# Two attention layers in one pipeline: the norm moved between row maxima, the tails one step later, a new order of units

**Trace summary.** One profiled execution on the slowest core, in us unless ns is written; L12 is line 12 of the kernel. 1 busy time (PEld: TensorE's weight loads), 2 busy tenths in 40 slices (PEclk: granted clock), 3 DMA queues, 4 the chain that ended last, 5 costly groups with the idle time before them and its releaser, 6 DMA issues.

```text
span 400.1 us, 9415 instructions
## 1 busy us (share of the span) xinstructions
PE 308.4 (77%) x2848; PEld 207.0 (52%) x2848; DVE 314.0 (78%) x1176; ACT 195.9 (49%) x484; POOL 85.3 (21%) x164
## 2 busy tenths in 40 slices
PE   2228798998787979798888988887887785678773
PEld 1124555655455646566555655564654564556442
DVE  7366798998968789798988889869889868656564
ACT  2441454554544554564645555455555454444452
POOL 9910011010201012121212112112113122111123
PEclk9998999999989999999999999999999999888899
DMA  7167645355434435445353544533535533233200
GB/s 226 30 169 197 153 113 147 125 138 145 116 100 137 123 111 139 141 138 145 118 159 118 149 142 123 155 110 115 141 132 141 155 111 121 89 104 108 102 25 20
DMA packets 51699, 50.36 MB, mean 126 GB/s; under 512 B 6209, under 2 KB 45250, under 8 KB 51650
## 3 DMA queue, kind: packets, MB, share of 16 engines
q1 hardware_dynamic: 51650, 49.77, 43.7%
HBM read 3.61 MB, written 1.05 MB: 12 GB/s over the span
## 4 chain that ended last, share of the span: by engine, by line
DVE 32%; PE 28%; issue 18%; SPq 8%; POOL 6%; DMA 6%; ACT 1%; POOLq 0%; DVEq 0%; ACTq 0%
DVE negmax L594 11%; DMA spread<-packed 6%; PE o_bank L395 4%; SPq L946 4%; PE score L351 4%; PE qk_bank L317 4%; DVE xs L663 3%; DVE scaled L658 3%; PE attend L377 3%; DVE stats L644 2%; SPq L920 2%; PE qk_bank L314 2%; PE attend L364 2%; DVE z L677 2%; PE t_bank L326 2%
## 5 line engine op out<-in xcount | busy, mean ns | idle before, releaser
L481 ACT ACTIVATE probs<-attend 128x512 f32<-128x512 f32 x192 | 113.4, 599 | 76.2 <-PE attend L377 46.6
L594 DVE TENSOR_REDUCE negmax<-score 128x4 f32<-128x512 f32 x192 | 128.4, 687 | 15.9 <-PE score L354 7.9
L351 PE MATMUL score<-spread,packed 128*128 128x512 f32 x192 | 98.6, 515 | 41.9 <-DVE negmax L594 22.0
L377 PE MATMUL attend<-spread,packed 128*128 128x512 f32 x192 | 90.7, 474 | 0.9 <-ACT probs L481 0.9
L351 PEld LDWEIGHTS score<-spread,packed 128*128 128x128 f32 x192 | 38.2, 199 | 74.3 <-DVE negmax L594 45.5
L395 PE MATMUL o_bank<-probs,v_aug 128*32 128x128 f32 x1536 | 56.4, 292 | 0.0
L395 PEld LDWEIGHTS o_bank<-probs,v_aug 128*32 128x32 f32 x1536 | 42.2, 116 | 9.8 <-issue 6.0
L508 ACT CAST negmax_T<-attend 32x128 fp32r<-32x128 f32 x48 | 12.2, 254 | 71.2 <-PE attend L364 71.2
L806 POOL TENSOR_TENSOR rstd<-var_eps,minus_half 128x1 f32<-128x1 f32 x32 | 17.6, 548 | 119.9 <-DVE var_eps L654 119.9
L377 PEld LDWEIGHTS attend<-spread,packed 128*128 128x128 f32 x192 | 37.6, 196 | 5.0 <-ACT probs L481 3.2
L317 PE MATMUL qk_bank<-xc_T,w_sb 128*128 128x128 f32 x192 | 32.8, 296 | 4.9 <-DVE junk L626 4.2
(11 more groups left out here) (89 smaller groups left out, 489.6 us busy)
## 6 DMA issues: line engine op xcount, KB each, us to landing
spread<-packed SPq DMA_DIRECT2D x192, 128.0 KB, 2.5
packed<-parts SPq DMA_DIRECT2D x144, 128.0 KB, 3.2
out_dram<-xs SPq DMA_DIRECT2D x16, 64.0 KB, 1.7
spread<-negmax_T SPq DMA_DIRECT2D x48, 16.0 KB
rows_sb<-rows_dram SPq DMA_DIRECT2D x1, 704.0 KB, 5.3
w_sb<-weights_dram SPq DMA_DIRECT2D x1, 576.0 KB, 4.8
packed<-len_mask SPq DMA_DIRECT2D x32, 8.0 KB
xs<-x_dram SPq DMA_DIRECT2D x1, 512.0 KB, 4.6
```

The source lines that it names most:

```text
L351: last = nc.tensor.matmul(dst[:, :], packed[:, i, q, 0, :], spread[:, i, :, q, 1, :], start=True, stop=l != SELF)
L377: last = nc.tensor.matmul(dst[:, :], packed[:, i, q, 1, :], spread[:, i, :, q, 0, :], start=True, stop=l != SELF)
L481: nc.scalar.activation(probs[:, q, :], attend_bank[q % 2][:, :], ACT.Exp, scale=float(DK) ** -0.5).then_inc(exp_done.sem, 1)
L594: nc.vector.tensor_reduce(negmax[:, :].rearrange("p (j q) -> p j q", q=QUADS)[:, :, q], score_bank[q % 2][:, :].rearrange("p (j t) -> p j ...
```

**Starting point.**

- median of 3 runs: 403.39 us (399.74 to 407.15)
- profiled execution, its own time: 401.91 us
- its span in the profile: 400.1 us
- DVE busy: 314.0 us (78%), 1176 instructions
- PE busy: 308.4 us (77%), 2848 instructions
- ACT busy: 195.9 us (49%), 484 instructions
- POOL busy: 85.3 us (21%), 164 instructions
- granted TensorE clock, mean of the span: 0.964 of full speed
- chain that ended last, shares of the span: DVE 32%, PE 28%, issue 18%, SP queue 8%, POOL 6%, DMA 6%

**Task.**

```python
mask0 = 1.0 - jnp.all(x == 0, axis=2, keepdims=True)
z = _mha(x, x, Wq1, Wk1, Wv1, mask0, causal=True)            # SELF
x1 = _layernorm(x + z, ln1_g, ln1_b)
mask1 = 1.0 - jnp.all(x1 == 0, axis=2, keepdims=True)
z = _mha(x1, context, Wq2, Wk2, Wv2, mask1, causal=False)    # CROSS
x2 = _layernorm(x1 + z, ln2_g, ln2_b)
z = jnp.maximum(x2 @ fc1_w.T + fc1_b, 0.0) * mask0           # tail of CROSS
z = (z @ fc2_w.T + fc2_b) * mask0
x3 = _layernorm(x2 + z, ln3_g, ln3_b)
# OUTER: Q from x3, K and V from context, all with biases
out = layernorm(softmax(Q K^T / sqrt(8)) V W_o^T + b_o + x3) * gamma + beta
# in _mha: lengths = number of energies of row 0 that are not 0;
# columns at or beyond the length get -inf before the softmax
```

**Patch.** On DVE, parts 2 to 6 of `attention_out` (mask and residual, statistics, mean and variance, epsilon, centring) of unit u are moved from the end of step u to between the four maxima of step u+1; part 7 follows the maxima. The tail runs two steps after its unit instead of one, on all engines, and on PE its three parts stand between the score matmuls instead of beside the projections. `low_parts` now stands before the division of unit u instead of behind most of the norm. On GpSimd (POOL) the inputs of the OUTER tail and both powers of -0.5 are regrouped to fit. The order of units keeps 7 places from SELF to CROSS, and asks for 9 places from CROSS to OUTER instead of 7. Two mask operations are left out: the row mask is taken directly as a maximum of "not equal 0" instead of a count and a comparison, and the length mask is multiplied by 1/length, with -BIG instead of 1 in the constant rows of `packed`, instead of by a separately computed -BIG. The loops run one step longer.

```diff
 N_WEIGHTS = 12
 LN1G, LN1B, LN2G, LN2B, LN3G, LN3B, FC2B, GAMMA, BETA, BO, BV = range(11)
 N_ROWS = 11
-APART = 7
+TO_CROSS, TO_OUTER = 7, 9
 
 
 def order_of_units():
 
-    order = [(SELF, m) for m in range(APART)]
-    order += [(CROSS, 0), (SELF, 7), (CROSS, 1), (SELF, 8), (CROSS, 2), (SELF, 9), (CROSS, 3), (OUTER, 0)]
-    for k in range(6):
-        order += [(SELF, 10 + k), (CROSS, 4 + k), (OUTER, 1 + k)]
-    order += [(CROSS, 10), (OUTER, 7), (CROSS, 11), (CROSS, 12), (OUTER, 8), (CROSS, 13), (CROSS, 14), (CROSS, 15)]
-    order += [(OUTER, m) for m in range(9, B)]
+    order = [(SELF, m) for m in range(TO_CROSS)]
+    for k in range(4):
+        order += [(CROSS, k), (SELF, 7 + k)]
+    order += [(CROSS, 4)]
+    for k in range(5):
+        order += [(OUTER, k), (SELF, 11 + k), (CROSS, 5 + k)]
+    order += [(CROSS, 10), (OUTER, 5), (CROSS, 11), (OUTER, 6), (CROSS, 12), (CROSS, 13), (CROSS, 14), (CROSS, 15)]
+    order += [(OUTER, m) for m in range(7, B)]
     return order
 
 
 ORDER = order_of_units()
 PLACE = {unit: n for n, unit in enumerate(ORDER)}
 assert len(PLACE) == UNITS
-assert all(PLACE[CROSS, m] >= PLACE[SELF, m] + APART and PLACE[OUTER, m] >= PLACE[CROSS, m] + APART
+assert all(PLACE[CROSS, m] >= PLACE[SELF, m] + TO_CROSS and PLACE[OUTER, m] >= PLACE[CROSS, m] + TO_OUTER
            for m in range(B))
 FIRST = {l: PLACE[l, 0] for l in range(LAYERS)}
 LOADS = (0, 1, 2, 4, 8, B)
...
         tail_T_ready = event("tail_T_ready", {CROSS: 1, OUTER: 1})
         hidden_ready = event("hidden_ready", {CROSS: 1})
 
-        prep = {SELF: event("prep0", {SELF: 2}), CROSS: event("prep2", {CROSS: 3})}
-        len_chain = event("len_chain", {SELF: 4, CROSS: 4})
+        prep = {SELF: event("prep0", {SELF: 1}), CROSS: event("prep2", {CROSS: 2})}
+        len_chain = event("len_chain", {SELF: 3, CROSS: 3})
         max_done = event("max_done", QUADS)
         parts_chain = event("parts_chain", 2)
         norm = event("norm", {SELF: 7, CROSS: 7, OUTER: 2})
...
                                      start=True, stop=True).then_inc(tail_2_done.sem, 1)
 
             def step(u):
-                before, last_front, front, ahead = plus(u, -1), plus(u, AHEAD - 1), plus(u, AHEAD), plus(u, LOOK)
+                before_2, last_front, front, ahead = plus(u, -2), plus(u, AHEAD - 1), plus(u, AHEAD), plus(u, LOOK)
                 attend(u, 0)
                 score(ahead, 0)
+                tail(before_2, 0)
                 attend(u, 1)
                 score(ahead, 1)
                 front_transpose(front)
                 attend(u, 2)
                 score(ahead, 2)
+                tail(before_2, 1)
                 attend(u, 3)
                 score(ahead, 3)
-                tail(before, 0)
+                tail(before_2, 2)
                 first_scores(last_front)
                 values(u)
                 transpose_negmax(ahead)
-                tail(before, 1)
                 project_qk(front)
                 project_v(front)
-                tail(before, 2)
                 transpose_o(u)
 
             pe.wait_ge(pool_setup, N_POOL_EARLY)
             front_transpose(0)
             project_qk(0)
             project_v(0)
-            for n in range(1 - AHEAD, UNITS + 1):
+            for n in range(1 - AHEAD, UNITS + 2):
                 step(n)
 
 
...
             def step(u):
                 front = plus(u, AHEAD)
                 exponentials(u, 0)
+                tail_evac(plus(u, -2), 0)
                 exponentials(u, 1)
                 evacuate_x_T(front)
                 exponentials(u, 2)
+                tail_evac(plus(u, -2), 1)
                 exponentials(u, 3)
-                tail_evac(plus(u, -1), 0)
                 evacuate_negmax(plus(u, LOOK))
-                tail_evac(plus(u, -1), 1)
                 evacuate_o(u)
                 high_parts(front)
                 evacuate_v(front)
...
                         dve.wait_ge(x_loaded[load_of(r)], 16)
                     else:
                         dve.wait_ge(x1_ready.sem, x1_ready(PLACE[SELF, r]))
-                    nc.vector.tensor_scalar(junk[l][:, :], xs[:, r, :], 0.0, 0.0, ALU.not_equal, ALU.add,
-                                            accum_out=count[l][:, :]).then_inc(prep[l].sem, 1)
-                elif part == 1:
-                    dve.wait_ge(prep[l].sem, prep[l](f, 1))
-                    nc.vector.tensor_scalar(mask[:, r:r + 1], count[l][:, :], 0.0, None, ALU.is_gt).then_inc(prep[l].sem, 1)
+                    nc.vector.tensor_scalar(junk[l][:, :], xs[:, r, :], 0.0, 0.0, ALU.not_equal, ALU.max,
+                                            accum_out=mask[:, r:r + 1]).then_inc(prep[l].sem, 1)
                 else:
                     dve.wait_ge(ctx_loaded[load_of(r)], 16)
                     dve.wait_ge(x_T_done.sem, x_T_done(plus(f, -1)))
-                    dve.wait_ge(prep[l].sem, prep[l](f, 2))
+                    dve.wait_ge(prep[l].sem, prep[l](f, 1))
                     nc.vector.tensor_scalar(ctx_m[:, :], ctx[:, r, :], mask[:, r:r + 1], None,
                                             ALU.mult).then_inc(prep[l].sem, 1)
 
...
                 elif part == 1:
                     dve.wait_ge(len_chain.sem, len_chain(f, 1))
                     nc.vector.reciprocal(len_inverse[:, :], length[:, :]).then_inc(len_chain.sem, 1)
-                elif part == 2:
+                else:
                     dve.wait_ge(len_chain.sem, len_chain(f, 2))
-                    nc.vector.tensor_scalar(len_big[:, :], length[:, :], len_inverse[:, :], -BIG, ALU.mult,
-                                            ALU.mult).then_inc(len_chain.sem, 1)
-                else:
-                    dve.wait_ge(len_chain.sem, len_chain(f, 3))
                     before = plus(f, -SLOTS)
                     dve.wait_ge(len_done[i].sem, len_done[i](before))
-                    nc.vector.tensor_scalar(len_mask[:, i, :], iota_t[:, :], length[:, :], len_big[:, :],
+                    nc.vector.tensor_scalar(len_mask[:, i, :], iota_t[:, :], length[:, :], len_inverse[:, :],
                                             ALU.is_ge, ALU.mult).then_inc(len_chain.sem, 1)
 
             def bn_stats(st, src, chain, unit, at):
...
 
             def step(u):
 
-                before, last_front, front = plus(u, -1), plus(u, AHEAD - 1), plus(u, AHEAD)
+                before, before_2, before_3 = plus(u, -1), plus(u, -2), plus(u, -3)
+                last_front, front = plus(u, AHEAD - 1), plus(u, AHEAD)
                 ahead, next_front = plus(u, LOOK), plus(u, AHEAD + 1)
                 maxima(ahead, 0)
+                tail_out(before_3, 6)
+                attention_out(before, 2)
+                maxima(ahead, 1)
+                attention_out(before, 3)
+                tail_out(before_2, 0)
+                attention_out(before, 4)
+                maxima(ahead, 2)
+                attention_out(before, 5)
                 attention_out(before, 6)
-                maxima(ahead, 1)
+                maxima(ahead, 3)
+                length_mask(last_front, 0)
+                split_maxima(ahead, 0)
+                length_mask(last_front, 1)
+                split_maxima(ahead, 1)
+                length_mask(last_front, 2)
                 attention_out(before, 7)
-                tail_out(plus(u, -2), 6)
-                maxima(ahead, 2)
-                maxima(ahead, 3)
-                split_maxima(ahead, 0)
-                length_mask(last_front, 0)
-                split_maxima(ahead, 1)
-                length_mask(last_front, 1)
-                length_mask(last_front, 2)
-                tail_out(before, 0)
-                length_mask(last_front, 3)
                 prepare(last_front, SELF, 0)
-                prepare(last_front, SELF, 1)
                 prepare(next_front, CROSS, 0)
-                tail_out(before, 1)
+                tail_out(before_2, 1)
                 prepare(next_front, CROSS, 1)
-                prepare(next_front, CROSS, 2)
+                tail_out(before_2, 2)
+                tail_out(before_2, 3)
+                low_parts(front)
+                tail_out(before_2, 4)
                 attention_out(u, 0)
-                tail_out(before, 2)
+                tail_out(before_2, 5)
                 attention_out(u, 1)
-                tail_out(before, 3)
-                attention_out(u, 2)
-                tail_out(before, 4)
-                attention_out(u, 3)
-                low_parts(front)
-                tail_out(before, 5)
-                attention_out(u, 4)
-                attention_out(u, 5)
 
             def clear_spread(i):
                 nc.vector.memset(spread[:, i, :, :, :, :].rearrange("p j q a s -> p (j q a s)").bitcast(F32),
...
                 nc.gpsimd.tensor_tensor(rstd2[:, :], var_eps2[:, :], minus_half[:, :],
                                         ALU.pow).then_inc(rstd2_ready.sem, 1)
 
-            def outer_inputs(u):
```

(38 more changed lines are left out.)

**Estimate beforehand.** The prediction took a loop between DVE and PE as the bound. Its terms summed to 0.67 us a step, taken as 0.4: 15 us over some 38 steps, less about 1 us, so 403.4 to 389 us; 8 in 10 between 376 and 401.

**Effect.** Faster: a run takes 5.5% less time than it did.

The kernel after the change takes 379.0 us (median of 4 runs, 376.7 to 381.8), against 402.0 us for the kernel before beside it. The ratio is 0.9449, with a 95% interval from 0.9351 to 0.9548. The profiled execution spans 380.0 us at a mean granted TensorE clock of 0.970 (0.964 before).

What follows compares the result with a forecast made beforehand.

Steps and rivals of the forecast that it cites:

- the discount: Sum of the terms, 0.67 us a step, taken as 0.4 us: DVE and PE near full, spread arrives late already.
- the tail's wait: DVE's 7.9 us wait for the tail's last matmul: most goes, 0.25 us a step.
- draining gains nothing: At the start and end of the run: filling and draining gain nothing; the added last step costs about 1 us.
- The norm between the maxima: Before a step's first maximum: less DVE work there, PE's third and fourth scores released earlier, 0.3 us a step gained.
- The removed operations: Two DVE operations left out, 3.6 and 2.8 us in 27 steps: 0.24 us a step, half counted.
- The strongest way to the other side: Later negated maxima, low halves holding DVE before the division: 0.25 us more a step, 413 us; slower by over 2%: 0.07.
- The spread transfers as the next limit: Scores asked for sooner, so the wait for spread transfers grows by what DVE gave: weaker result, near 397 us.

**Why the prediction was right, and where its sum was not.**

**The outcome.** The forecast was 389 us, between 376 and 401, and faster; measured were 379.0 us. The direction and the range held, the gain was 23 us instead of 14. Its parts, though, are not those of the forecast's sum: a term of about 11 us (before the discount) brought nothing, and an effect of 8 to 9 us that had no term took its place. That these two nearly cancelled is luck; what the forecast had right is that the tail's wait in the loop between TensorE and VectorE could go.

**The main cause: the tail was taken out of a chain between TensorE and VectorE.** It brought about 15 of the 23 us. The kernel before, with the new order of units and without the two mask operations, took 395.8 us (ratio to the kernel before 0.975). With the tail one step later and in its new place as well, and the norm and the low halves where the kernel before has them, it took 380.5 us (0.939). With the tail as late, but its matmuls back in their old place in a step (first behind the last score, last ahead of the transposed output), it took 397.3 us (0.983, on another chip than the 0.939). By these ratios the place alone is 18 us there.

In the kernel before, a CROSS tail puts two matmuls and a ReLU on ScalarE between the split maxima (the row maxima, parted into high and low for TensorE) and the next division, and VectorE stands 1.70 us for the last matmul before it can do y and then divide, 2.40 us after the split maxima. The tail's statistics and epsilon follow behind the division, where they delay the next maxima. In the new place the tail's matmuls fill TensorE between the scores, and VectorE does y, its statistics and epsilon while TensorE projects: with norm and low halves in their old place the division comes after 1.93 us, with that work already done. The 30 steps in the middle of the run took 210.9 us so, against 224.4 us with the old pipeline, the same order and no mask operations. With the tail's matmuls back in their old place and VectorE's order left, the same work stands behind the wait and ahead of the division, which then comes after 3.15 us. The forecast named the wait and gave it 0.25 us a step, some 10 us before its discount for full engines. It counted the idle time, and not that VectorE's work for the tail moves into what is left of the wait for the transposed output.

**The delay is what permits the place, and no gain by itself was found.** The later tail in the old place gave 0.983, where the old pipeline with the same order and mask operations gave 0.975, with overlapping intervals. The two differ also in the tail's statistics, ahead of the division in the first and behind it in the second. The new place without the delay was not run. By the program, the input of a CROSS tail, x2, is finished only between the maxima of the step after its unit, so a tail one step behind its unit would have to wait for it at the beginning of the step.

The Trainium skill, Trainium Architecture — The Big Picture, section "What this means for kernel authors", says that TensorE does not block VectorE unless a semaphore stands between them. The trace agrees: where y came after the wait for the tail, VectorE stood 1.70 us for that semaphore and the division behind it was late, though the output that it reads did not depend on the tail.

**The order of units was missing in the sum.** With the new order alone the kernel before took 396.9 us against 405.4 us (ratio 0.977, interval 0.974 to 0.981). In the old order four OUTER units stood only 7 places behind their CROSS units. Their front stage starts 5 steps ahead, in the very step in which VectorE finishes x3, and TensorE, in order, stopped there with scores and attention queued behind: four stops, 11.0 us in the trace, up to 3.31 us each. Moving a single unit, so that three of the four had 8 places, took 8.7 us of these stops away and made the kernel about 6 us faster (ratio 0.984, interval 0.979 to 0.989). The forecast's sum has no term for the order, and says that draining gains nothing; the last 8 steps went from 57.1 to 44.8 us, to 48.4 us with the order alone, in part because a CROSS unit left them.

**The norm between the maxima: the step that fell.** The forecast expected 0.3 us a step, about 11 us, before its discount, from fewer operations between the division and the first maximum. The stretch did shrink, from 2.11 to 0.54 us in the step that was read and from 1.85 to 0.99 us in the mean of 30 steps. But with the norm put back the kernel took 381.1 us (ratio 0.939), no more than with it moved (0.945 and 0.947 in two measurements). The maxima come earlier and last longer: between 100 and 340 us, TensorE's wait for free score banks was 10.0 us shorter, its wait for the split maxima 10.7 us longer. The forecast expected such a loss and took it for smaller than the gain.

**The two rearrangements stand in for each other.** With the tail in its old place, moving the norm and the low halves is worth about 12 us: 385.8 us with both moved, 397.3 us with both put back (ratios 0.954 and 0.983, on two chips). With them moved, the tail's new place in turn is worth only some 3 us (0.954 and 0.947, overlapping intervals), where it is worth 18 us without them. So each is a remedy for VectorE's share of the same loop, the tail's place the stronger one, and the second one taken adds little or nothing. Which of norm and low halves carries the 12 us was not separated.

**The removed operations.** Counted with half of their 0.24 us a step, 4.6 us before the discount, they gave 1.1 us, within the noise (396.9 and 395.8 us with and without them). VectorE has 11 us less to do and waits in their place.

**The strongest way to the other side** was low halves ahead of the division holding VectorE for ScalarE. The hold is there, 10.8 us between 100 and 300 us, but it costs nothing measurable: with the norm put back, the kernel took 381.1 us with the low halves ahead of the division and 380.5 us with them behind the norm's statistics, both a ratio of 0.939.

**The spread transfers as the next limit.** The loads of score weights waited 18.9 us for them where it was 13.0 us (100 to 300 us), and the queue and the DMAs went from 14% to 38% of the chain that ended last. The forecast named this as the way to a weaker result near 397 us, which did not come, and gave as the reason that the scores are asked for sooner. For the growth of the wait no such reason is needed: with the new order alone, in a kernel of 396.9 us, the wait was already 19.2 us. Why the order lengthens it, and what the transfers cost the kernel after, stays open.

The gains in sequence: order 8 to 9 us, mask operations about 1 us, the tail's new place about 15 us beyond these (ratio 0.975 to 0.939), the norm and the low halves 0 or slightly less. Taken in another sequence, the tail's place and the norm with the low halves would share their part differently.

**What to carry to other kernels.**

- When two engines hand work back and forth once per step, write down what each has to execute, in order, between the handovers, waits and foreign work alike. Work that belongs to an older unit goes where its engine waits anyway, and delaying it by a step is worth it only if the order inside the step then changes.
- A software pipeline has distances between producer and consumer units, and a distance that just avoids a deadlock can still stop an in-order engine in mid-step. Look at the irregular steps (here 10.1 and 10.2 us where the mean of the middle is 7.3 us) before the mean step.
- Two changes that relieve the same loop need not add up: from the kernel with neither, the tail's place brought 18 us alone, the norm and low halves 12 us, and both together about 15 us. Undo each alone and both together before either is credited.

**What was not expected of the hardware.**

Operations taken off an engine that is 78% busy left no clear trace in the time: 11 us of VectorE operations gone, 1.1 us measured. And a stop of TensorE seems not to be paid in full: removing three of the four stops, 8.7 us in the trace, brought 6.7 us by the ratio (interval 4.7 to 8.7 us), and the new order, without any of the 11.0 us, brought 9.2 us (7.6 to 10.7 us), though it changes more than the stops.
